# Reciprocals of the softmax denominators, moved from VectorE to GpSimd in two halves

### What does this kernel compute?

```python
x = x + 0.5 * ffn(layernorm(x))          # top-2 counts over 8 experts weigh relu(x @ W_e + b_e)
q, k, v = up-projected latents; rotary on half of each head
scores = einsum("bhqd,bhkd->bhqk", q, k) / sqrt(8), causal
att = softmax(scores)
x = x + (einsum("bhqk,bhkd->bhqd", att, v)) @ Wc
x = x + 0.5 * ffn(layernorm(x))
```

### Which lines change?

The reciprocal of group n - 1 is no longer computed by DVE in group n, except for the last group's. GpSimd computes it as `den` to the power of -1, with a tensor of -1 as exponent, 16 columns at a time: the first half behind the mask of batch 4 (and the staging of the values), ahead of the second split of the maxima, the second half behind the mask of batch 6; in the last group both stand behind the mask of batch 4. `rec_ready` counts two for each group. The order of the SP queue stays.

```diff
+        neg_one = sb("neg_one", [P, DEN_W])
...
             def store_reciprocals(n):
-                sp.wait_ge(rec_ready, n + 1)
+                sp.wait_ge(rec_ready, 2 * n + 2)
...
+            def invert(n, half):
+
+                cols = slice(half * DEN_W // 2, (half + 1) * DEN_W // 2)
+                pool.wait_ge(den_loaded, 16 * HG * (n + 1))
+                atleast(pool, rec_written, 16 * n)
+                nc.gpsimd.tensor_tensor(rec[:, cols], den[:, cols], neg_one[:, cols], ALU.pow).then_inc(rec_ready, 1)
...
                     if b == 4 and not last:
                         stage_values(n + 1, (r + 1) % N_RING)
+                    if b == 4 and not first:
+                        invert(n - 1, 0)
+                    if b == (4 if last else 6) and not first:
+                        invert(n - 1, 1)
+                    if b == 4 and not last:
                         split_maxima(n + 1, 1)
...
-                    if s == INVERT_SLOT and not first and not last:
-                        invert(n - 1)
                 if last:
                     for it in range(B - 1):
                         divide_outputs(it)
-                        if it == 0:
-                            invert(n - 1)
                         add_outputs(it, work)
-
-            def invert(n):
-                v.wait_ge(den_loaded, 16 * HG * (n + 1))
-                atleast(v, rec_written, 16 * n)
-                nc.vector.reciprocal(rec[:], den[:]).then_inc(rec_ready, 1)
...
                 if it == 0:
-                    invert(N_GROUP - 1)
+
+                    v.wait_ge(den_loaded, 16 * HG * N_GROUP)
+                    v.wait_ge(rec_written, 16 * (N_GROUP - 1))
+                    nc.vector.reciprocal(rec[:], den[:]).then_inc(rec_ready, 2)
```

More of the change, by code:

```diff
@@ L57 @@
 N_MASK_OPS = 6
-INVERT_SLOT = 25
 N_RING = 3
@@ L407, in store_y @@
                 apart(sp, sp_passed)
-                atleast(sp, rec_ready, n)
+                atleast(sp, rec_ready, 2 * n)
                 for j in range(HG):
@@ L510, in _ @@
             nc.gpsimd.memset(neg_half[:], -0.5).then_inc(consts, 1)
+            nc.gpsimd.memset(neg_one[:], -1.0).then_inc(consts, 1)
             for e in range(E):
@@ L533, in _ @@
                     -BIG).then_inc(mask_built, 1)
-            pool.wait_ge(consts, 10)
+            pool.wait_ge(consts, 11)
             with pool.Fori(0, PAIRS) as it:
@@ L654, in _ @@
             front(0)
-            act.wait_ge(consts, 10)
+            act.wait_ge(consts, 11)
             nc.scalar.copy(ident_bf[:], ident[:]).then_inc(ident_cast, 1)
@@ L847, in _ @@
                 nc.vector.tensor_copy(up[n][:, 1, :, DHE + 1:DH:2], even).then_inc(rot_w, 1)
-            v.wait_ge(consts, 10)
+            v.wait_ge(consts, 11)
             add_gate_biases(0)
@@ L1048, in weight_product @@
                 ins.then_inc(w_prod, 1)
-            pe.wait_ge(consts, 10)
+            pe.wait_ge(consts, 11)
             pe.wait_ge(gate_loaded, 16)
```

### What does the profiler show before the change?

One profiled execution on the slowest core, in us unless ns is written; L12 is line 12 of the kernel. 1 busy time (PEld: TensorE's weight loads), 2 busy tenths in 40 slices (PEclk: granted clock), 3 DMA queues, 4 the chain that ended last, 5 costly groups with the idle time before them and its releaser, 6 DMA issues.

```text
span 686.1 us, 14767 instructions
## 1 busy us (share of the span) xinstructions
PE 625.1 (91%) x5428; PEld 313.2 (46%) x5428; DVE 586.5 (85%) x1197; ACT 379.1 (55%) x758; POOL 165.5 (24%) x282
## 2 busy tenths in 40 slices
PE   2999885996999999999999999999999988668997
PEld 1974332553334444444444444444444333654443
DVE  6468889898997999999999999999999646457887
ACT  1610000454136988898898889888988965220000
POOL 4161001365202222312222222222222223000000
PEclk9999999899558999999999999999999999557999
DMA  9000000144300111111111111111110131200112
GB/s 293 25 1 0 0 1 0 46 136 163 116 34 16 56 31 32 58 52 31 36 58 50 29 40 57 47 33 41 57 44 17 39 107 63 70 1 0 31 32 61
DMA packets 34084, 34.40 MB, mean 50 GB/s; under 512 B 9952, under 2 KB 24544, under 8 KB 34016
## 3 DMA queue, kind: packets, MB, share of 16 engines
q1 hardware_dynamic: 34016, 33.50, 16.1%
HBM read 22.11 MB, written 10.75 MB: 48 GB/s over the span
## 4 chain that ended last, share of the span: by engine, by line
PE 77%; DVE 12%; issue 4%; DMA 3%; ACT 1%; POOL 1%; SPq 1%; DVEq 0%; POOLq 0%; ACTq 0%
PE bank L1151 23%; PE bank L1133 17%; PE bank L1036 15%; PE bank L1119 9%; DVE pmax L906 4%; PE bank L993 3%; PE bank L1115 2%; PE bank L985 2%; PE bank L1046 1%; DVE stats L737 1%; DVE prob L863 1%; PE bank L1162 1%; PE bank L1023 1%; DMA parts_dram<-parts 1%; PE bank L1102 1%
## 5 line engine op out<-in xcount | busy, mean ns | idle before, releaser
L906 DVE TENSOR_REDUCE pmax<-bank 128x1 f32<-128x512 f32 (+2 forms) x576 | 350.2, 682 | 12.0 <-PE bank L1119 11.9
L704 ACT ACTIVATE prob<-bank 128x512 f32<-128x512 f32 x576 | 312.3, 606 | 58.1 <-PE bank L1133 51.4
L1119 PE MATMUL bank<-stack_k,stack_q 48*128 48x128 bf16 (+2 forms) x1280 | 197.5, 275 | 1.9 <-DVE pmax L906 1.8
L1133 PE MATMUL bank<-stack_q,stack_k 50*128 50x512 bf16 (+3 forms) x768 | 191.3, 333 | 0.1
L1151 PE MATMUL bank<-prob,v_st 128*32 128x256 f32 (+2 forms) x2304 | 185.8, 395 | 0.5 <-POOL prob L599 0.5
L599 POOL TENSOR_SCALAR_AFFINE_SELECT prob<-prob 128x512 f32<-128x512 f32 x128 | 79.7, 641 | 213.1 <-ACT prob L704 213.1
L1036 PE MATMUL bank<-xnt_all,ews 128*128 128x512 f32 x256 | 118.6, 622 | 8.0 <-DVE acc_odd L827 4.5
L1133 PEld LDWEIGHTS bank<-stack_q,stack_k 50*128 50x128 bf16 x768 | 56.8, 94 | 130.6 <-ACT prob L704 109.7
L1119 PEld LDWEIGHTS bank<-stack_k,stack_q 48*128 48x128 bf16 x1280 | 88.2, 97 | 24.3 <-DVE pmax L906 15.2
L1036 PEld LDWEIGHTS bank<-xnt_all,ews 128*128 128x128 f32 x256 | 50.2, 200 | 70.7 <-issue 57.5
L1151 PEld LDWEIGHTS bank<-prob,v_st 128*32 128x32 f32 x2304 | 45.8, 108 | 53.5 <-issue 39.7
(11 more groups left out here) (94 smaller groups left out, 416.8 us busy)
## 6 DMA issues: line engine op xcount, KB each, us to landing
parts_dram<-parts SPq DMA_DIRECT2D x16, 384.0 KB, 3.5
stack_q<-parts_dram SPq DMA_DIRECT2D x32, 96.0 KB
stack_k<-parts_dram SPq DMA_DIRECT2D x32, 96.0 KB
x_sb<-x SPq DMA_DIRECT2D x4, 512.0 KB, 6.1
stack_q<-parts_dram SPq DMA_DIRECT2D x32, 64.0 KB
stack_k<-parts_dram SPq DMA_DIRECT2D x32, 64.0 KB
y_dram<-y_sb SPq DMA_DIRECT2D x64, 32.0 KB
y_sb<-y_dram SPq DMA_DIRECT2D x8, 256.0 KB, 2.8
```

What stands on the lines that cost most here:

```text
L704: nc.scalar.activation(prob[:, s % N_PBUF, :], st_ps[index % N_RING][:], ACT.Exp, scale=SCALE).then_inc(exp_done, 1)
L906: ins = nc.vector.tensor_reduce(pmax[:, j, qt:pieces[-1][0] + 1:step, c:c + 1], work[w][:].rearrange("p (a t) -> p a t", t=tiles * P), AX. ...
L1119: ins = nc.tensor.matmul(work[w][:, col:col + tiles * P], stack_q[r][rows, j // 2, qt * P:(qt + 1) * P], stack_k[r][rows, j // 2, k0 * P:( ...
L1133: ins = nc.tensor.matmul(st_ps[index % N_RING][:, col:col + w], stack_k[r][rows, j // 2, kt * P:(kt + 1) * P], stack_q[r][rows, j // 2, q: ...
```

### How long did it take before?

| what | value |
|---|---|
| time, median of 3 | 686.98 us (686.29 to 689.74) |
| the profiled execution | 687.78 us, span 686.1 us |
| PE, DVE, ACT, POOL busy | 91%, 85%, 55%, 24% of the span |
| 355 to 380 us: PE, DVE, ACT, POOL busy | 24.93, 24.33, 22.11, 7.43 of 25.00 us, granted clock 1.00 |
| reciprocals on DVE | 16, 341 ns each, 128 x 32 |
| store of the reciprocals, issue to landing | 1.4 us (median of 16) |

### What did the forecast say?

TensorE was taken to bound the kernel in the attention groups. To 687 us came 33, namely 31 of waits in 14 groups and 2 in the last group, with VectorE's relief hidden: 720 us, between 702 and 740.

### What happened to the run time?

Run time went up by 8.9%.

The changed kernel took 749.61 us (median of 4 runs, 747.13 to 749.69) against 687.26 us of the kernel before (4 runs): a ratio of 1.0885, with a 95% interval of 1.0865 to 1.0906. That is 62 us more. The profiled execution has a span of 747.8 us.

The account below looks back on a forecast made before the run.

Parts of the forecast that it names:

- The main cause: At the head of each of 14 groups, TensorE newly waits some 2.2 us for the second maxima load, 31 us.
- The length of a power: On GpSimd, a half of 16 columns takes between 1.65 us (no growth) and 3.29 us (proportional), likeliest 3.1.
- The step that failed first: At the group heads, 14 new waits of some 2.2 us add 31 us, with nothing added for a slower clock.
- The step that failed second: In the last group, both halves stand ahead of the mask of batch 6, which may cost 2 us more.
- VectorE's relief: Removing VectorE's 0.34 us reciprocals in 14 groups frees at most 5 us, hidden behind the new wait.
- the first power fit: On GpSimd, the first half almost fits into 2.99 us of idle time, moving the mask of batch 6 about 0.1 us.

### Why was the prediction wrong?

The change moves the reciprocals of softmax denominators from VectorE (0.34 us each) to GpSimd, where each is done as two powers of 16 columns. The forecast was 720 us, between 702 and 740; the kernel took 749.6 us, which is 62 us more than before and not 33.

**The main cause, foreseen.** The SP queue issues in order, and in it the store of the reciprocals stands ahead of the second half of the next group's row maxima, for which TensorE waits at the head of each group. With the reciprocals late, TensorE waited 14 times, 27.9 us in all, or 2.0 us each; the forecast was 2.2 us each and 31 us. When only these two entries of the queue were exchanged, with every power left on GpSimd, the kernel took 705.17 instead of 749.61 us. The Trainium skill's page "DMA: Bandwidth & Descriptors", section "Anatomy of one DMA — SWDGE (gpsimd) path", says that any semaphore wait of a DMA happens on the issuing sequencer before dispatch; the trace agrees: the load of the maxima, whose own data had been ready since 400.6, left 0.41 us after the store that waited for the power (404.70 and 404.29).

**The length of a power.** It was put between 1.65 and 3.29 us, likeliest 3.1, from a power of 8 columns that took 1.65. It took 2.90 us. This step held.

**The step that failed first: a wait was counted at its own length.** The sum took 14 waits of 2.2 us and let everything behind them run as fast as before, so a slower clock stood in it at nothing. But the granted clock of TensorE, 1.00 through these groups before, fell to 0.50 behind many of the waits, for some 6 us where it was followed, and matmuls took 0.60 instead of 0.39 us. With the waits kept, but each filled with nine matmuls that change no result, the clock stayed at 1.00 through the groups and the kernel took 736.46 us, 13.2 less, in spite of the added work. From the first store of reciprocals on, 13 groups took 15.7 us less, so the clock is worth 16 to 18 us. The exchange of the two queue entries takes away the waits and the low clock, which fits its 44.4 us against 28 of waits alone. The Trainium skill's page "TensorE: Matmul & The Clock Gate", section "What's actually happening", says that "the default state is throttled, and activity releases the throttle". The trace agrees: TensorE stood for 1.87 us until 406.87, the clock had fallen by 408, and after it had been busy without a break it was back at 1.00 from 416 on.

**The step that failed second: the last group was put at 2 us, for a late mask.** The forecast had the two powers delay the mask of batch 6 there; that was not what mattered. Both stand behind the mask of batch 4, the SP queue loads the second set of outputs only behind the store of these reciprocals, and TensorE's program needs that set in the middle of the group: it waited 14.0 us, against 2.5 before. With that one reciprocal back on VectorE the kernel took 737.89 us, 11.7 less. The same queue had been read for the maxima and not for what follows the store in the last group.

**VectorE's relief.** At most 5 us were counted and then held to be hidden. With both waits removed and 14 reciprocals still on GpSimd the kernel took 691.73 us, 0.6% over the kernel before (0.4% to 0.8%), so nothing came back. In that trace TensorE stands in each of 14 groups, 9.2 us in all, ahead of the transposition of a split that stands behind the first power; in one group it was 0.58 us, and VectorE then waited 0.46 us for TensorE, more than the 0.34 that it had been spared. The forecast had the first power fit to within 0.1 us ahead of the next mask; that sum was right for the mask, and left out the split between them, which has a reader of its own.

In figures, the 62 us are about 28 us of waits at the heads of the groups, 16 to 18 us of low clock behind them and 12 us in the last group. The 4 to 6 us that remain are put down to late splits, as TensorE stood 5.2 us in 14 groups ahead of their transposition; no run shows that part by itself.

### What carries over to other kernels?

When work moves to a slower engine, look up who issues on its result, and then read everything that stands behind that entry in the same queue, in each variant of the loop, the last one too: here a store that nobody needed soon held up loads that TensorE stood waiting for. A new wait of the engine that bounds the kernel costs more than its length where the clock falls behind it, so price it with the matmuls at the lower clock as well. Freed time on an engine that is nearly full but not the last to be waited for should be counted at nothing until a trace shows that its successor waited for it; here none of it came back.

### What did the runs show of the hardware?

A power with a tensor exponent on GpSimd took 1.64 us for 128 x 8 and 2.90 us for 128 x 16, that is about 0.16 us per further column; the reciprocal of 128 x 32 on VectorE took 0.34 us, a seventeenth of two such powers. Behind a gap of about 2 us in TensorE's work, in stretches where it was busy otherwise, the granted clock fell to 0.50 in some groups and not in others; with matmuls that change no result in the gap it was 1.00 in every stretch from 250 to 550 us. What tells the groups apart in which it fell was not settled.
